# Down weights' signs in pairs, fp32 first loads, and another order around the down projection

## The diff under test

- Down weights: the signs of a pair of units are taken in four consecutive projection slots (of 4 per step), two quarters per slot, a pair every 7 slots. The loads of `wds` go quarter by quarter, four ahead, and the store of pair k stands at slot 12 + 7k, before that slot's loads.
- First loads: the first x tiles and the first weights come by SyncE's queue as fp32 into staging buffers, and ScalarE and VectorE convert them to bf16. They came by GpSimd's queue, converted on the way.
- Down projection: 8 buffers for the partial sums that are read back (`uld`, 4 before) and 5 for weights (6 before). The last stored part and the two pieces that depend on it are issued by ScalarE; the order of the first loads differs.
- End: the rows that are already complete (`hrow`) are loaded, scaled and stored by GpSimd and its queue, instead of SyncE's loads and stores and ScalarE's scaling; the deviation of a block is asked for one tile earlier than its use.

```diff
-UNITS = {}
-for _s in range(2, 30):
-    UNITS[_s] = 2 if _s in (6, 12, 18, 24) else 1
+
+SLOTS = {4 + 7 * k + i // 2: [(2 * k + (i + j) // 4, (i + j) % 4) for j in (0, 1)]
+         for k in range(16) for i in (0, 2, 4, 6)}
...
-W_ORDER = (0, 4, 5, 1, 2, 3)
+W_ORDER = (0, 4, 1, 2, 3)
...
+        F = place([("_f0", [128, 16, 512], BF16), ("wqs", [128, 4096], F32), ("xs", [128, 16, 512], F32),
+                   ("_f1", [128, 16384], BF16), ("vbs", [128, 8192], F32), ("_f2", [128, 6144], F32),
+                   ("ks", [128, 4096], F32)])
+        wqs, xs, vbs, ks = F["wqs"], F["xs"], F["vbs"], F["ks"]
...
-                   ("pa5", [128, 16, 512], F16), ("wb4", [128, 16, 512], F8), ("wb5", [128, 16, 512], F8),
-                   ("r13", [128, 4, 512], F32), ("r2", [128, 4, 512], F32),
-                   ("uld", [128, 4, 512], F32), ("xld", [128, 4, 512], F32), ("ct", [128, RING, 512], F32)])
...
+            for i in range(4):
+                e.dma_start(xs[:, 4 * i:4 * i + 4, :], xt_h[0, :, 4 * i:4 * i + 4, :]).then_inc(xs_in[i], 16)
+                e.dma_start(wqs[:, 1024 * i:1024 * (i + 1)], wa_h[0, :, 1024 * i:1024 * (i + 1)]).then_inc(wqs_in[i], 16)
+            for i in range(2):
+                e.dma_start(ks[:, 2048 * i:2048 * (i + 1)], wa_h[0, :, 4096 + 2048 * i:4096 + 2048 * (i + 1)]
+                            ).then_inc(ks_in[i], 16)
+            for i in range(4):
+                e.dma_start(vbs[:, 2048 * i:2048 * (i + 1)], wa_h[0, :, 8192 + 2048 * i:8192 + 2048 * (i + 1)]
+                            ).then_inc(vbs_in[i], 16)
+            for i in range(4):
+                e.wait_ge(x_cast, i + 1)
+                e.dma_start(xs[:, 4 * i:4 * i + 4, :], xt_h[1, :, 4 * i:4 * i + 4, :]).then_inc(xs_in[i], 16)
+
+            def load_wds(i):
+
+                if i >= 128:
+                    return
+                if i >= 4:
+                    e.wait_ge(wd_sgn, i - 3)
+                e.dma_start(wds[:, i % 4, :], wd_h[i // 4, i % 4, :, :]).then_inc(wds_in[i % 4], 16)
...
-            n_in = n_out = 0
+            n_in = 4
             for s in range(STEPS):
                 if s == 0:
-                    e.wait_ge(vb_in[0], 16)
-                    load_wds(0)
-                    n_in = 1
-                for _ in range(UNITS.get(s, 0)):
-                    if n_in < 32:
+                    e.wait_ge(w_cast, 6)
+                    for i in range(4):
+                        load_wds(i)
+                for slot in range(4):
+                    q = 4 * s + slot
+                    if slot == 3 and s > 0:
+                        store_so(s - 1)
+                    if q >= 12 and (q - 12) % 7 == 0 and (q - 12) // 7 < 16:
+                        store_pair((q - 12) // 7)
+                    for _ in SLOTS.get(q, ()):
                         load_wds(n_in)
                         n_in += 1
-                if s > 0:
-                    store_so(s - 1)
-                for _ in range(UNITS.get(s, 0)):
-                    if n_out % 2 == 1:
-                        store_pair(n_out // 2)
-                    n_out += 1
...
-                    if n >= 4:
-                        e.wait_ge(f_made, U_USE[n - 4] + 1)
+                    if n >= 8:
+                        e.wait_ge(f_made, U_USE[n - 8] + 1)
                     e.wait_ge(ct_out[slot], 16 * count)
-                    e.dma_start(uld[:, n % 4, :], acc[name][r["nt"], r["j"], :, cols]).then_inc(uld_in[n % 4], 16)
+                    e.dma_start(uld[:, n % 8, :], acc[name][r["nt"], r["j"], :, cols]).then_inc(uld_in[n % 8], 16)
...
-                while n_load < 112 and n_load <= i + (2 if n_load // 16 == 4 else 4):
+                while n_load < 112 and n_load <= i + 4:
...
-            load_w(2)
             e.wait_ge(pm, 7 * 127)
             for i in (0, 1):
                 e.wait_ge(p_out[i], 16 * 31)
             load_p(0, "a11")
             load_w(0)
+            load_p(0, "a12", 0, 15)
             load_p(0, "a21")
-            load_p(0, "a12", 0, 15)
             store_p(62)
             e.wait_ge(pm, 7 * 128)
             load_p(0, "a22", 0, 15)
-            for n in (3, 4, 5):
+            for n in (2, 3, 4):
                 load_w(n)
-            store_p(63)
-            for i in (0, 1):
-                e.wait_ge(p_out[i], 16 * 32)
-            load_last("a12")
-            load_last("a22")
+            e.wait_ge(p31_in[1], 16)
             for o in range(6):
                 for k in range(7):
                     e.wait_ge(iv_mm, 28 * o + 4 * k + 4)
-                    load_w(7 * o + k + 6)
+                    load_w(7 * o + k + 5)
...
-            load_w(48)
-            e.wait_ge(s_sum, 4 * 6 + 3)
-            for name in ("h11", "h12"):
-                for key, (slot, count) in STORED.items():
-                    if key[0] == name:
-                        e.wait_ge(ct_out[slot], 16 * count)
-            load_hrow(0)
-            load_hrow(1)
+            load_w(47)
             for k in range(4):
                 store_tile(96 + k)
+            e.wait_ge(iv_mm, 28 * 6 + 8)
+            load_w(48)
...
-            for i in range(4):
-                store_hrow(i)
-                load_hrow(i + 2)
...
-            def wd_sign(q):
-
-                nonlocal n_wd
-                unit = n_wd // 4
+            def wd_sign(unit, q):
...
+            for i in range(4):
+                cols = slice(1024 * i, 1024 * (i + 1))
+                e.wait_ge(wqs_in[i], 16)
+                e.activation(wset[0][:, cols], wqs[:, cols], AF.Copy).then_inc(w_cast, 1)
+            for i in range(2):
+                e.wait_ge(ks_in[i], 16)
+                e.activation(wset[0][:, 4096 + 2048 * i:4096 + 2048 * (i + 1)], ks[:, 2048 * i:2048 * (i + 1)], AF.Copy
+                             ).then_inc(w_cast, 1)
             e.wait_ge(ready, 1)
             for s in range(STEPS):
-                units = UNITS.get(s, 0)
-
                 def signs(slot):
-                    for i in range(slot * units, (slot + 1) * units):
-                        wd_sign(i % 4)
+                    for unit, q in SLOTS.get(4 * s + slot, ()):
+                        wd_sign(unit, q)
...
+            def deviation(first, last, step):
+                e.wait_ge(st_var, step)
+                e.activation(fin[:, 0, first:last], mv[:, first:last, 1], AF.Sqrt, bias=eps_ln).then_inc(st_sd, 1)
...
+            e.dma_start(pod[:, 1, :, 31, :].transpose([1, 0, 2]), pp[:, 1, :, :]).then_inc(p_out[1], 16)
+            for i in (0, 1):
+                e.wait_ge(p_out[i], 16 * 32)
+            for nt, name in enumerate(("a12", "a22")):
+                e.dma_start(p_place(0, name)[:, 15, :], pod[0, nt, :, 31, :]).then_inc(p31_in[nt], 16)
...
-            for i in range(4, 8):
-                row(i)
             for i in range(8):
-                block_y(i)
+                deviation(8 + i, 9 + i, 2 + i)
+                if i > 0:
+                    block_y(i - 1)
+            block_y(7)
...
+            def cast_x(t, i):
+                e.wait_ge(xs_in[i], 16 * (t + 1))
+                if t == 1:
+                    e.wait_ge(w_cast, 4)
+                e.tensor_copy(x_fm[t][:, 4 * i:4 * i + 4, :], xs[:, 4 * i:4 * i + 4, :]).then_inc(x_cast, 1)
+
+            for i in range(4):
+                cast_x(0, i)
...
+                if s == 0:
+                    for i in range(4):
+                        cols = slice(2048 * i, 2048 * (i + 1))
+                        e.wait_ge(vbs_in[i], 16)
+                        e.tensor_copy(wset[0][:, 8192 + 2048 * i:8192 + 2048 * (i + 1)], vbs[:, cols]
+                                      ).then_inc(vb_cast, 1)
+                    for i in range(4):
+                        cast_x(1, i)
...
+            def scale_rows(first, last, step):
...
-            for i in range(4):
-                e.dma_start(x_fm[0][:, 4 * i:4 * i + 4, :], xt_h[0, :, 4 * i:4 * i + 4, :]).then_inc(x0_in[i], 16)
-                load_part(0, 1024 * i, 1024 * (i + 1), w0_in[i])
-            load_part(0, 4096, 8192, k_in[0])
-            load_part(0, 8192, 16384, vb_in[0])
-            for t in range(1, 4):
-                load_x(t)
+            e.wait_ge(x_cast, 8)
+            load_x(2)
+            load_x(3)
+            e.wait_ge(vb_cast, 4)
...
-                for _ in range(UNITS.get(s, 0)):
-                    outer_sums(n_wd)
-                    if n_wd % 2 == 1:
-                        inner_sums(n_wd // 2)
-                    n_wd += 1
+                for q in range(4 * s, 4 * s + 4):
+                    if q >= 4 and (q - 4) % 7 == 0 and (q - 4) // 7 < 16:
+                        k = (q - 4) // 7
+                        outer_sums(2 * k)
+                        outer_sums(2 * k + 1)
+                        inner_sums(k)
...
+            e.wait_ge(iv_mm, 28 * 6 + 4)
+            e.wait_ge(s_sum, 4 * 6 + 3)
+            for name in ("h11", "h12"):
+                for key, (slot, count) in STORED.items():
```

(109 more changed lines are left out.)

## What the kernel has to compute

```python
# x: (8, 2048, 2048) float32
def attn(x, Wq, Wk, Wv, Wb, Wo):               # 16 heads of 128
    q, k, v = heads(x @ Wq), heads(x @ Wk), heads(x @ Wv)
    u = sigmoid(heads(x @ Wb)) * v
    # causal linear attention with a state that is carried on, chunk by chunk:
    # o = tril(q k^T) u + state q ;  state += u^T k
    return scan(q, k, u) @ Wo

def ffn(x, W_g, W_u, W_d):                     # hidden 8192
    xq = activation_quant(rms_norm(x))         # 8 bit levels per row
    p = silu(xq @ sign(W_g).T) * (xq @ sign(W_u).T)
    return p @ sign(W_d).T

x = layernorm(x + attn(x, Wq, Wk, Wv, Wb, Wo))
y = layernorm(x + ffn(x, W_g, W_u, W_d))
```

## Baseline

| | |
|---|---|
| time, median of 3 runs | 3946.63 us (3911.51 to 4435.45) |
| profiled execution, its own time | 3946.24 us |
| span of the slowest core (others from 3878.0) | 3944.7 us |
| PE busy | 3506.1 us (89%) |
| DVE / ACT / POOL busy | 1628.5 / 1078.7 / 1264.0 us |
| first stage, end of its last projections | about 1340 us |
| PE busy from 250 to 400 us of the span | 97.9 of 150 us |
| PE busy from 3500 to 3700 us | 179.0 of 200 us |
| PE busy from 3850 to 3900, and from 3900 to 3945 us | 26.6 of 50, and 0 of 45 us |

### One profiled run, no edit

How to read it: one execution, slowest core, us unless ns; L and a number is a source line. 1 busy time by engine, 2 the same in 40 slices (tenths; PEclk the granted TensorE clock), 3 DMA queues, 4 the chain that set the end, 5 groups by cost and what they waited for, 6 DMA issues and landing times.

```text
span 3944.7 us, 49394 instructions; the slowest of 8 cores (3878.0 to 3944.7 us)
## 1 busy us (share of the span) xinstructions
PE 3506.1 (89%) x16960; PEld 1617.5 (41%) x16960; DVE 1628.5 (41%) x2362; ACT 1078.7 (27%) x1481; POOL 1264.0 (32%) x497
## 2 busy tenths in 40 slices
PE   7975959749696999899999999999999989999793
PEld 3432424324242444344444444444444434444341
DVE  0111111111111467755555555555555434544653
ACT  0212212112221244333333333333333200000013
POOL 0444757547574001433333333333333200000000
PEclk8887989879898999999999999999999999999896
DMA  9367374573735654244444444443334568879978
GB/s 170 75 140 163 104 173 109 131 165 111 184 99 124 185 187 150 94 127 129 128 127 126 123 124 130 128 128 126 123 123 124 187 223 257 277 248 270 276 261 266
DMA packets 306387, 630.48 MB, mean 160 GB/s; under 512 B 17632, under 2 KB 192224, under 8 KB 287456
## 3 DMA queue, kind: packets, MB, share of 16 engines
q1 hardware_dynamic: 300816, 576.98, 47.5%
q0 software_dynamic: 5328, 50.33, 8.1%
HBM read 496.17 MB, written 181.40 MB: 172 GB/s over the span
## 4 chain that ended last, share of the span: by engine, by line
PE 69%; DMA 11%; SPq 6%; POOL 6%; issue 4%; DVE 2%; DVEq 1%; ACT 1%; ACTq 0%; POOLq 0%
PE pb L982 38%; PE pb L1033 12%; PE pb L866 6%; PE pb L924 5%; DMA wds<-wd 5%; PE pb L861 5%; SPq L324 5%; POOL ts L1386 2%; POOL ts L1380 1%; POOL ts L1382 1%; DMA y<-hrow 1%; DMA wset<-wa 1%; DMA uld<-u 1%; DMA xld<-x1d 1%; DMA pod<-pp 1%
## 5 line engine op out<-in xcount | busy, mean ns | idle before, releaser
L982 PE MATMUL pb<-xo,ao 128*128 128x512 f16 x4096 | 927.9, 379 | 7.3 <-DVE cc L1176 3.1
L1033 PE MATMUL pb<-wb,pa 128*128 128x512 fp8e4 x3136 | 690.5, 383 | 52.4 <-DMA pa<-pod 21.9
L982 PE MATMUL pb<-xt,ao 128*128 128x512 f16 x3072 | 708.2, 380 | 9.0 <-DVE xt L1149 9.0
L982 PEld LDWEIGHTS pb<-xo,ao 128*128 128x128 bf16 x4096 | 400.6, 98 | 493.5 <-issue 13.6
L861 PE MATMUL pb<-x_fm,wset 128*128 128x512 bf16 x2048 | 484.4, 392 | 59.5 <-DVE u_tok L1072 38.8
L866 PE MATMUL pb<-wset,x_fm 128*128 128x512 bf16 x2048 | 492.8, 400 | 4.7 <-DMA wset<-wa 4.7
L692 ACT ACTIVATE rr<-pb 128x512 f32<-128x512 f32 x384 | 229.3, 597 | 946.6 <-PE pb L982 920.9
L1033 PEld LDWEIGHTS pb<-wb,pa 128*128 128x128 f16 x3136 | 308.8, 99 | 434.2 <-issue 73.7
L982 PEld LDWEIGHTS pb<-xt,ao 128*128 128x128 bf16 x3072 | 301.0, 98 | 373.9 <-issue 14.0
L1418 POOL TENSOR_TENSOR ao<-ao 128x1024 bf16<-128x1024 bf16 x64 | 135.8, 2121 | 701.0 <-ACT ao L663 701.0
L861 PEld LDWEIGHTS pb<-x_fm,wset 128*128 128x128 bf16 x2048 | 201.2, 100 | 296.9 <-issue 114.0
(11 more groups left out here) (113 smaller groups left out, 3235.9 us busy)
## 6 DMA issues: line engine op xcount, KB each, us to landing
stg<-wgu SPq DMA_DIRECT2D x256, 512.0 KB, 3.9
wds<-wd SPq DMA_DIRECT2D x128, 512.0 KB, 7.0
pod<-pp SPq DMA_DIRECT2D x64, 896.0 KB, 4.9
pa<-pod SPq DMA_DIRECT2D x26, 2048.0 KB, 13.1
wb<-tbd SPq DMA_DIRECT2D x49, 1024.0 KB, 8.1
tbd<-tb SPq DMA_DIRECT2D x64, 448.0 KB, 6.4
uld<-u SPq DMA_DIRECT2D x96, 256.0 KB, 8.3
tbd<-ts SPq DMA_DIRECT2D x48, 448.0 KB, 6.8
```

The lines of the kernel that those rows point to most:

```text
L982: mm = e.matmul(pb[4 * (g % 2) + bank][:, :], ao[u % 2][:, wk, kt * 128:(kt + 1) * 128], x[:, kt, :], start=start and kt == 0, stop=kt == ...
L1033: mm = e.matmul(pb[bank + j][:, :], pblk[:, kt, j * 128:(j + 1) * 128], wblk[:, kt, :], start=not more and kt == 0, stop=kt == 15, skip_gr ...
```

## Timing with the edit

Faster: a run takes 4.0% less time than it did.

The changed kernel takes 3766.2 us in the median of its four runs, and its undisturbed runs are 0.960 of those of the kernel before, with a 95% interval of 0.957 to 0.963: 4.0% faster. In some runs of either kernel the cores of one die ran slower at a lower granted clock (3966.6 us once after, up to 4435 us before); they are left out of every ratio.

A forecast was written before the change was run, and what follows sets the result against it. The prediction took TensorE to be bound by the down weights' preparation, through ScalarE's signs waiting for loads behind a store. It summed 3946.6 - 187 (waits) - 30 (slower matmuls, other waits) - 40 (end, sums' ring) = 3690 us, range 3615 to 3800 us.

The forecast's parts named there:

- this mechanism: Down weights: the next loads and half the next signs go ahead of a pair's store, which waits for GpSimd's sums.
- What bounds the kernel there: First stage: TensorE waits 234.1 us for the scan's state on ScalarE, which stands before a sign whose load has not come.
- the first stage's term: Where the change acts first: 187 us of TensorE's waits removed, and about 30 us more.
- 80% of the 234.1 us: TensorE's waits for the scan's state: this share was taken as removed, 187 us.
- 30 us for slower matmuls and other waits: First stage: an estimated gain from the slower matmuls after each stall and the other waits there.
- "sometimes": Down weights: a store colliding with the next heads' weights still stalls the signs now and then; the share removed was 80%.
- its own way to no gain: Late stores colliding with denser loads hold signs some 15 us in each of 16 pairs; fifth weight buffer starves TensorE: about 3960 us.
- The first loads: Start of the kernel: they move as many bytes from HBM as before, so nothing was counted for them.
- The down projection and the end: Scaled rows leave SyncE's queue and the ring of sums is deeper: 40 us counted as an estimate.
- the store of a scaled row: At the end, scaled rows no longer hold SyncE's queue, where one such store took 12.90 us; part of the 40 us.

## Looking back

### Why the prediction was right in direction and too large in size

**The main cause of the gain** is the place of the down weights' loads in SyncE's order, ahead of the store of a pair of units, which waits for GpSimd's sums. Moving the stores behind those loads in the old kernel, and nothing else, gave 0.969 of its time (two runs), where the whole change gave 0.960; moving the store ahead of them again in the changed kernel gave 1.027. ScalarE's wait for these loads fell from 330.9 to 47.2 us with the change. The prediction named this mechanism, and it held. Taking the signs in pairs added nothing net that can be measured: the whole down weights' part gave 0.971 (0.968 to 0.974), the order alone 0.969. In the first stage it may even have cost, as the median core, in one profile each, ended it some 149 us earlier than before with the order alone and 118 us earlier with the whole part. The order alone together with the rest of the change was not tried.

**What bounds the kernel there** was stated rightly: TensorE waited for the scan's state, which ScalarE copies, because ScalarE stood in front of a sign whose load had not come. With the down weights' part put back as it was, TensorE's wait for the state was 246.9 us again and ScalarE's for the loads 339.6 us.

**The step that failed is the size of the first stage's term.** The prediction took 80% of the 234.1 us of TensorE's waits as removed, 187 us, and added 30 us for slower matmuls and other waits, 217 us in sum. The stage gave 123 us by the medians of the cores. The waits, now for the state and the mask, fell to 141.0 us on the slowest core, which is 40% removed (by the medians 105 of 233 us, so that 18 us are left in place of the 30). It had expected that a store collides with the next heads' weights "sometimes", and its own way to no gain had each of the 16 pairs hold the signs for 15 us, 240 us in all, by late stores. In fact the change made the collision the rule: six of six times on every core, against two of six before, since GpSimd issues the weights right behind the sum that also releases the store. Each time one part of the store took 25 to 28 us to issue (slowest core) instead of about 1, and the sign that needed its buffer waited: ScalarE's waits for a store grew from 37.9 to 208.5 us. With those loads left out the kernel took 0.924 of before (waits 28.7 us); with all of them issued earlier, 0.944 (waits 71.0 us), against 0.960. So the collisions are worth 65 us at least, the greater part of the 94 us that were missing, and together with the bytes of the loads up to 140 us.

**A second cost was not seen:** the signs now begin in slot 4, when the DMA engines are full with the first loads (share 0.99). TensorE was busy 19.0 of the 40 us from 80 to 120 us of the span, against 39.7 us with the old signs under the new first loads. That may be another 20 us of the 94; how much of it reaches the end of the stage was not measured.

**The first loads** were counted as nothing. That held within 10 us: with the down weights' part as before and everything else changed, no stall followed them, and the first stage was 10 us shorter by the medians, less certain than it looks because two cores of the profile before ran at a lower clock there.

**The down projection and the end** were forecast at 40 us. From the first matmul of the down projection to the end the median core took 37 us less, and 39 us less where only the down weights' part was put back. That kernel took 0.990 of before, some 41 us. The size was right, but the reason only in part: the prediction put the store of a scaled row first. 27 of the 37 us lie between the first and the last matmul (medians 736.2 and 709.4 us), and 10 us behind the last. Of the 27, some 6 are a shorter wait for the first operands (medians 21.9 and 15.4 us); the others come behind it, where partial sums are read back; the runs don't say which change gave them. The rows' store did not get shorter; it moved. This is the chain that ended last in the changed kernel (start us, us, what):

```profile
3695.68 15.85 DMA y<-hrow
3711.57 0.49 issue
...
3713.14 2.06 POOL hrow L1484
3715.24 0.52 issue
3715.77 13.77 DMA y<-hrow
...
3743.60 8.01 DMA hrow<-h
```

A row's store took 7.1 to 15.9 us in this chain, against 8.1 to 12.9 us in that of the kernel before. GpSimd waits for it before it loads the row after the next, so its loop of eight rows ran from 3641 us to 3754 us, and the last row's store to the end. SyncE and ScalarE are free of it, but the new queue ends as late as they do. The deeper ring, the weight buffer and the order of loads were not tried apart.

**The sum.** Forecast was 3690 us of 3946.6, or 0.935; measured 3766.2 us and 0.960. The terms for the end (40 forecast, 37 measured) and for the first loads stand; the first stage gave 123 of 217 us. The two times understate the miss, because the sum starts from a high run of the kernel before, which took 3909.9 to 3929.6 us beside four of the experiments; that 3766.2 us lies between the 3615 and 3800 us forecast is owed in part to this.

### What to carry to other kernels

On a queue that issues in order, put what is wanted soon and depends on little ahead of what waits for a long computation, and count the slack from the timeline's real instants (here 44.5 us, where the schedule's steps suggested 30). When a change frees a wait, look for what now starts at the same moment: two large transfers released by one event met every time here, and issuing one of them earlier, between the sums, was worth 65 us. And give a background task that begins early a look at what the DMA engines do then.

### What the runs showed of the hardware that was not expected

- One part of a store, 448 KB, took 25.2 to 27.6 us to issue on SyncE when three loads on GpSimd's queue (4 MB as written) had gone out in the 4 us before, and 47.8 us beside the output projection's weights (slowest core of the changed kernel). Of its other parts most took under 1.7 us, and none over 4.9 us. In one such stretch, 527 to 553 us, the DMA share was 1.00. The Trainium skill's page "DMA: Bandwidth & Descriptors", section "Queues, rings and completion order", says that each DMA engine goes round between the queues that it has work for, packet by packet. That a store and the loads, started together on two queues, both take long agrees with it; the turns themselves no run here shows.
- After a stall TensorE came back slowly: 16 projection matmuls took 5.75 us at 570.5 us of the changed kernel and 3.45 us later on. The granted clock was 0.78 from 556 to 600 us, a mix of its two levels of 1.2 and 2.4 GHz, with PE idle before; from 3540 to 3640 us, busy throughout, it was 0.99.
- In the kernel before, core 2 had a granted clock of 0.81 from 60 to 200 us, with TensorE busy throughout (16 matmuls in 4.20 us), while cores 0 and 5 had 1.00 from 60 to 180 us. Core 3 had 0.81 from 80 to 200 us too, and cores 2 and 3 were the two slowest of that profile. With the down weights' part alone it was cores 4 and 5 (0.79 to 0.81 from 120 to 200 us), with only the order changed cores 0 and 1 (0.81 from 80 to 200 us), and in the profile of the changed kernel none while TensorE was busy. It is not the load of matmuls alone: from 1700 to 2900 us TensorE was busy without a gap on all 8 cores, before and after, at 1.00. Nothing in the traces says why. It is a likely reason why the two profiled spans differ by more (182 us, 4.6%) than the times (4.0%).
